# Unused matmuls in two attentions' first batches, and a feed-forward's rounding and normalisation on other engines

## What was changed

In L2's attention TensorE issues 14 matmuls (bf16, 128x128 by 128x512) whose result nobody uses before it transposes the first group's x, 8 before its first projection of context keys, and 3 before each other projection of that group. In L3's attention it issues 4 at the start, 8 after the output bias, 12 ahead of the first key projection, where the wait for constants now stands, and 3 before the group's query and value projections. In L2's feed-forward GpSimd normalises x, in a loop that is written out; ScalarE rounds h, with a scale and a bias of its own; the clips at -128 and 127 are gone, of x and of h, and the steps behind read the rounded value directly.

```diff
--- before.py
+++ after.py
@@ -86,6 +86,19 @@
         part(i, turns - 1, False)
     for i in range(lag * (lanes - 1)):
         part(i, turns, False)
+
+
+def unrolled(eng, turns, lanes, places, steps):
+    lag = places // lanes
+    for i in range(places + min(steps), places * (turns + 1) + lag * (lanes - 1)):
+        turn, i = i // places - 1, i % places
+        for l in sorted(range(lanes), key=lambda l: (i - lag * l) % places):
+            place = (i - lag * l) % places
+            own_turn = turn if i >= lag * l else turn - 1
+            if place in steps and 0 <= own_turn < turns:
+                steps[place](own_turn, l)
+            if place - places in steps and 0 <= own_turn + 1 < turns:
+                steps[place - places](own_turn + 1, l)
 
 
 PHASES = range(8)
@@ -1263,7 +1276,13 @@
                                    start=True, stop=True)
                 mm.then_inc(s.front_w, 1)
 
+            def keep_warm(times):
+                for _ in range(times):
+                    pe.matmul(t_ps[:, 0, :], m.identb[:], m.maskneg[:, 0:512], start=True, stop=True)
+
             def project(job, n):
+                if n == 0:
+                    keep_warm({"xt": 14, "kca": 8}.get(job, 3))
                 if job == "xt":
                     transpose_x(n)
                 elif job in ("kxa", "kxb"):
@@ -1693,11 +1712,16 @@
 
         @block.tensor
         def _(pe):
+            def keep_warm(times):
+                for _ in range(times):
+                    pe.matmul(t_ps[:, 0, :], m.identb[:], m.maskneg[:, 0:512], start=True, stop=True)
+
+            keep_warm(4)
             pe.wait_ge(s.bv, 1)
             pe.matmul(tail[:, 0:D], bv_all[:], m.wo3[:], start=True, stop=False)
             pe.matmul(tail[:, 0:D], m.ones_row[:], m.rows[:, m.row_bo3, :], start=False, stop=True
                       ).then_inc(s.tail_w, 1)
-            pe.wait_ge(s.const, 44)
+            keep_warm(8)
 
             def front_free(what):
                 if front_at[what]:
@@ -1711,6 +1735,9 @@
                 mm.then_inc(s.front_w, 1)
 
             def project_k(n, st):
+                if n == 0 and st == 0:
+                    keep_warm(12)
+                    pe.wait_ge(s.const, 44)
                 front_free((("ka", "kb")[st], n))
                 cols = slice(GROUP * SC * n, GROUP * SC * (n + 1))
                 pe.matmul(front[:, 0:GROUP * SC], wk[:, st, :], m.ct[:, cols], start=True, stop=False)
@@ -1718,10 +1745,14 @@
                           ).then_inc(s.front_w, 1)
 
             def project_q(n, st):
+                if n == 0:
+                    keep_warm(3)
                 front_free((("qa", "qb")[st], n))
                 pe.matmul(front[:], wq[:, st, :], xt[n % 2][:], start=True, stop=True).then_inc(s.front_w, 1)
 
             def project_v(n):
+                if n == 0:
+                    keep_warm(3)
                 front_free(("v", n))
                 for l in range(GROUP):
                     b = GROUP * n + l
@@ -2078,7 +2109,7 @@
     PLACES = 16
     ROUND = 1.5 * 2 ** 23
     s = semaphores(nc, ctx, "f2", "lr wsum wsum_ps wmean wclip wscale wr1 wr2 wq wg stats mv var_eps rstd xn mx clip rcp qs dq xa "
-                   "xb xq xt_ps xt gu_ps sg h hmx hclip hrcp hqs hdq ha hb hq ht_ps ht y_ps x")
+                   "xq xt_ps xt gu_ps sg h hmx hclip hrcp hqs hdq ha hq ht_ps ht y_ps x")
 
     def nth(turn, lane):
         return turn * LANES + lane + 1
@@ -2094,7 +2125,7 @@
         wsum, wmean, wscale = sb("wsum", [128, 3]), sb("wmean", [128, 3]), sb("wscale", [128, 3])
         wdg = sb("wdg", [128, 1])
         ones = sb("ones", [128, 128])
-        less_round = sb("less_round", [128, 1])
+        less_round, plus_round = sb("less_round", [128, 1]), sb("plus_round", [128, 1])
         lane = [Names(
             stats=sb(f"stats{l}", [S, 6]), mv=sb(f"mv{l}", [S, 2]), var_eps=sb(f"var{l}", [S, 1]),
             rstd=sb(f"rstd{l}", [S, 1]), xn=sb(f"xn{l}", [S, D]), mx=sb(f"mx{l}", [S, 2]), clip=sb(f"clip{l}", [S, 2]),
@@ -2144,12 +2175,17 @@
         @block.scalar
         def _(act):
             def integers_x(t, l):
-                act.wait_ge(s.xb, nth(t, l))
-                act.activation(lane[l].xq[:], lane[l].xn[:], ACT.Identity, bias=less_round[:]).then_inc(s.xq, 1)
+                act.wait_ge(s.xa, nth(t, l))
+                act.activation(lane[l].xq[:], lane[l].xa[:], ACT.Identity, bias=less_round[:]).then_inc(s.xq, 1)
+
+            def round_h(t, l):
+                act.wait_ge(s.hqs, nth(t, l))
+                act.activation(lane[l].sg[:], lane[l].h[:], ACT.Identity, bias=plus_round[:], scale=lane[l].qs[:, 1:2]
+                               ).then_inc(s.ha, 1)
 
             def integers_h(t, l):
-                act.wait_ge(s.hb, nth(t, l))
-                act.activation(lane[l].hq[:], lane[l].h[:], ACT.Identity, bias=less_round[:]).then_inc(s.hq, 1)
+                act.wait_ge(s.ha, nth(t, l))
+                act.activation(lane[l].hq[:], lane[l].sg[:], ACT.Identity, bias=less_round[:]).then_inc(s.hq, 1)
 
             def copy_xt(t, l):
                 act.wait_ge(s.xt_ps, nth(t, l))
@@ -2164,20 +2200,26 @@
                 act.wait_ge(s.ht_ps, nth(t, l))
                 act.copy(lane[l].ht[:], ps_b[l][:, 0:FC * S].rearrange("p (c n) -> p c n", c=FC)).then_inc(s.ht, 1)
 
-            act.wait_ge(s.lr, 1)
+            act.wait_ge(s.lr, 2)
             staggered(act, TURNS, LANES, PLACES, {
-                -1: integers_x, 0: copy_xt, 1: silu, 8: integers_h, 9: copy_ht})
+                -1: integers_x, 0: copy_xt, 1: silu, 7: round_h, 8: integers_h, 9: copy_ht})
 
         @block.gpsimd
         def _(pool):
             pool.memset(less_round[:], -ROUND).then_inc(s.lr, 1)
+            pool.memset(plus_round[:], ROUND).then_inc(s.lr, 1)
             pool.memset(ones[:], 1.0).then_inc(s.wsum, 1)
 
             def root_ln(t, l):
                 pool.wait_ge(s.var_eps, nth(t, l))
                 inverse_root(pool, lane[l].rstd[:], lane[l].var_eps[:], m, s.rstd)
 
-            staggered(pool, TURNS, LANES, PLACES, {-7: root_ln})
+            def normalise(t, l):
+                pool.wait_ge(s.rstd, nth(t, l))
+                pool.tensor_scalar(lane[l].xn[:], m.x[:, bass.ds((t * LANES + l) * D, D)], lane[l].mv[:, 0:1],
+                                  lane[l].rstd[:], ALU.subtract, ALU.mult).then_inc(s.xn, 1)
+
+            unrolled(pool, TURNS, LANES, PLACES, {-7: root_ln, -6: normalise})
 
         @block.vector
         def _(dve):
@@ -2202,11 +2244,6 @@
             def stats(t, l):
                 token_stats(dve, m, s, lane[l], t * LANES + l, nth(t, l))
 
-            def normalise(t, l):
-                dve.wait_ge(s.rstd, nth(t, l))
-                dve.tensor_scalar(lane[l].xn[:], m.x[:, bass.ds((t * LANES + l) * D, D)], lane[l].mv[:, 0:1],
-                                  lane[l].rstd[:], ALU.subtract, ALU.mult).then_inc(s.xn, 1)
-
 
             def maximum(t, l):
                 dve.wait_ge(s.xn, nth(t, l))
@@ -2230,11 +2267,6 @@
                 dve.wait_ge(s.qs, nth(t, l))
                 dve.tensor_scalar(lane[l].xa[:], lane[l].xn[:], lane[l].qs[:, 0:1], ROUND, ALU.mult, ALU.add
                                   ).then_inc(s.xa, 1)
-
-            def clip_x(t, l):
-                dve.wait_ge(s.xa, nth(t, l))
-                dve.tensor_scalar(lane[l].xn[:], lane[l].xa[:], ROUND - 128, ROUND + 127, ALU.max, ALU.min
-                                  ).then_inc(s.xb, 1)
 
             def hidden(t, l):
                 dve.wait_ge(s.dq, nth(t, l))
@@ -2259,16 +2291,6 @@
                 dve.wait_ge(s.hrcp, nth(t, l))
                 dve.tensor_scalar(lane[l].qs[:, 1:2], lane[l].rcp[:, 1:2], 127.0, None, ALU.mult).then_inc(s.hqs, 1)
 
-            def round_h(t, l):
-                dve.wait_ge(s.hqs, nth(t, l))
-                dve.tensor_scalar(lane[l].sg[:], lane[l].h[:], lane[l].qs[:, 1:2], ROUND, ALU.mult, ALU.add
-                                  ).then_inc(s.ha, 1)
-
-            def clip_q(t, l):
-                dve.wait_ge(s.ha, nth(t, l))
-                dve.tensor_scalar(lane[l].h[:], lane[l].sg[:], ROUND - 128, ROUND + 127, ALU.max, ALU.min
-                                  ).then_inc(s.hb, 1)
-
             def residual(t, l):
                 xb = m.x[:, bass.ds((t * LANES + l) * D, D)]
                 dve.wait_ge(s.hdq, nth(t, l))
@@ -2276,8 +2298,8 @@
                 dve.scalar_tensor_tensor(xb, ps[l][:, 1, 0:D], lane[l].dq[:, 2:3], xb, ALU.mult, ALU.add).then_inc(s.x, 1)
 
             staggered(dve, TURNS, LANES, PLACES, {
-                -7: stats, -6: normalise, -5: maximum, -4: clip, -3: scale, -2: round_x, -1: clip_x,
-                3: hidden, 4: maximum_h, 5: clip_h, 6: scale_h, 7: round_h, 8: clip_q, 12: residual})
+                -7: stats, -5: maximum, -4: clip, -3: scale, -2: round_x,
+                3: hidden, 4: maximum_h, 5: clip_h, 6: scale_h, 12: residual})
 
 
 @sublayer
```

## The program it belongs to

```python
def _L2_ffn_ref(x, w_gate, w_up, w_down):          # 128 -> 512 -> 128
    def _weight_quant(w):
        scale = 1.0 / jnp.clip(jnp.mean(jnp.abs(w)), 1e-05)
        wq = jnp.clip(jnp.round(w * scale), -1.0, 1.0) / scale
        return w + jax.lax.stop_gradient(wq - w)
    def _act_quant(x):
        scale = 127.0 / jnp.clip(jnp.max(jnp.abs(x), axis=-1, keepdims=True), 1e-05)
        xq = jnp.clip(jnp.round(x * scale), -128.0, 127.0) / scale
        return x + jax.lax.stop_gradient(xq - x)
    def _bitlinear(x, w):
        return jnp.einsum('bsi,oi->bso', _act_quant(x), _weight_quant(w))
    gate = jax.nn.silu(_bitlinear(x, w_gate))
    up = _bitlinear(x, w_up)
    return _bitlinear(gate * up, w_down)
...
    x = x + jnp.tanh(g_xattn[2]) * _L2_xattn_ref(_layernorm(x, axis=-1), ctx_1024, ...)
    x = x + jnp.tanh(g_ffn[2]) * _L2_ffn_ref(_layernorm(x, axis=-1), L2_ffn_w_gate, L2_ffn_w_up, L2_ffn_w_down)
    x = x + jnp.tanh(g_xattn[3]) * _L3_xattn_ref(_layernorm(x, axis=-1), ctx_1024, mask, ...)
```

## The kernel as it stood

| | before |
|---|---|
| median of 3 runs | 2908.97 us |
| profiled execution: its own time, its span | 2918.4 us, 2916.7 us |
| TensorE matmul busy | 2441.4 us (84%) |
| VectorE busy | 1632.1 us (56%) |
| ScalarE busy | 1255.0 us (43%) |
| GpSimd busy | 568.2 us (19%) |
| mean granted TensorE clock | 0.904 |

### Profiler output for the unedited kernel

One profiled execution on the slowest core, in us unless ns is written; L12 is line 12 of the kernel. 1 busy time (PEld: TensorE's weight loads), 2 busy tenths in 40 slices (PEclk: granted clock), 3 DMA queues, 4 the chain that ended last, 5 costly groups with the idle time before them and its releaser, 6 DMA issues. The chain is left out here.

```text
span 2916.7 us, 49063 instructions
## 1 busy us (share of the span) xinstructions
PE 2441.4 (84%) x18594; PEld 1694.0 (58%) x18594; DVE 1632.1 (56%) x4551; ACT 1255.0 (43%) x2498; POOL 568.2 (19%) x682
## 2 busy tenths in 40 slices
PE   5999999499899998998899996999999454888461
PEld 2777777477778777777566663455555122556341
DVE  4999999545455444547656653444543794454401
ACT  3676676345554555436323321333333452444130
POOL 2444444000000000002000003322221114210324
PEclk9999999799999999999999996899999555999576
DMA  2000000200000000001000000000000002000122
GB/s 80 4 3 2 3 3 1 96 1 0 0 0 0 0 0 0 0 11 51 1 1 1 0 1 11 1 2 1 2 2 2 1 0 65 2 2 2 42 63 69
DMA packets 36031, 38.23 MB, mean 13 GB/s; under 512 B 5488, under 2 KB 29872, under 8 KB 35248
## 3 DMA queue, kind: packets, MB, share of 16 engines
q1 hardware_dynamic: 28160, 23.34, 2.5%
q10 hardware_dynamic: 5680, 8.75, 1.0%
q0 software_dynamic: 2048, 4.20, 0.5%
HBM read 27.88 MB, written 8.39 MB: 12 GB/s over the span
## 5 line engine op out<-in xcount | busy, mean ns | idle before, releaser
L133 POOL TENSOR_TENSOR f_rstd<-f_var,minus_half 128x1 f32<-128x1 f32 (+1 forms) x136 | 79.2, 600 | 1045.8 <-DVE f_var L115 820.3
L1574 DVE TENSOR_REDUCE a_low<-a_s 128x4 f32<-128x820 f32 x128 | 129.5, 1011 | 243.9 <-PE a_s L1294 243.9
L755 DVE SCALAR_TENSOR_TENSOR f_hh<-f_ps,f_bu,f_hg 128x256 f32<-128x256 f32 x256 | 111.3, 479 | 166.6 <-ACT f_hg L639 166.6
L639 ACT ACTIVATE f_hg<-f_ps,f_bg 128x256 f32<-128x256 f32 x256 | 106.9, 471 | 206.8 <-PE f_ps L581 206.7
L1049 ACT ACTIVATE f_silu<-f_up 128x512 f32<-128x512 f32 x128 | 76.4, 597 | 237.4 <-PE f_up L997 237.2
L1125 DVE TENSOR_TENSOR f_hid<-f_silu,f_up 128x512 f32<-128x512 f32 x128 | 87.8, 687 | 117.0 <-ACT f_silu L1049 110.0
L590 PE MATMUL f_ps<-f_hh,f_wd 128*128 128x256 f32 x512 | 133.0, 382 | 16.4 <-DVE f_hh L755 16.4
L996 PE MATMUL f_up<-f_xt,f1w_w 128*128 128x512 f32 x256 | 135.8, 613 | 8.7 <-DVE f_hid L1125 8.6
L1006 PEld LDWEIGHTS f_y<-f1w_w,f_hid 128*128 128x128 f32 x1024 | 123.1, 192 | 26.8 <-issue 26.8
L581 PE MATMUL f_ps<-f_sl_all,f_wg 128*128 128x256 f32 x512 | 133.1, 382 | 5.8 <-ACT f_t_all L635 5.8
L997 PE MATMUL f_up<-f_xt,f1w_w 128*128 128x512 f32 x256 | 133.4, 603 | 0.0
(11 more groups left out here) (448 smaller groups left out, 6016.3 us busy)
## 6 DMA issues: line engine op xcount, KB each, us to landing
f1w_w<-in_L_ffn_W ACTq DMA_DIRECT2D x3, 1024.0 KB, 8.5
a_c<-in_ctx SPq DMA_DIRECT2D x64, 38.5 KB
f_wg<-in_L_ffn_Wg SPq DMA_DIRECT2D x1, 2048.0 KB, 9.6
f_wu<-in_L_ffn_Wu SPq DMA_DIRECT2D x1, 2048.0 KB, 14.0
f3w_w<-in_L_ffn_w ACTq DMA_DIRECT2D x1, 2048.0 KB, 8.0
f_rows_in<-f_zeros SPq DMA_DIRECT2D x4, 512.0 KB, 4.0
f_rows<-f_rows_in SPq DMA_DIRECT2D x8, 256.0 KB, 4.9
f_rows_out<-f_rows SPq DMA_DIRECT2D x8, 256.0 KB, 2.3
```

Of the source, the lines that this page charges most:

```text
L133: pool.tensor_tensor(out, in_, m.minus_half[0:in_.shape[0], 0:n], ALU.pow).then_inc(done, 1)
L639: ge = act.activation(hg[e % 2][:, c, :], gate_ps[e % 2][:, c, :], ACT.Gelu, bias=bg[:, e, c:c + 1])
L755: mul = dve.scalar_tensor_tensor(hh[k][:, c, :], up_ps[k][:, c, :], bu[:, e, c:c + 1], hg[k][:, c, :], ALU.add, ALU.mult)
L1574: dve.tensor_reduce(low_g, s_ps[:, :, 0:2 * SK].rearrange("p g (j n) -> p g j n", j=PAIR), AX.X, ALU.max, negate=True).then_inc(s.mx, 1)
```

## Timing with the edit

Run time went down by 1.2%.

| | before | after |
|---|---|---|
| median | 2909.26 us (4 runs, 2908.95 to 2913.53) | 2872.86 us (4 runs, 2871.42 to 2877.88) |
| profiled execution's span | 2916.7 us | 2870.7 us |
| mean granted TensorE clock | 0.904 | 0.923 |
| TensorE / VectorE / ScalarE / GpSimd busy | 2441 / 1632 / 1255 / 568 us | 2421 / 1595 / 1274 / 594 us |

The ratio of the medians is 0.9875, 95% interval 0.9858 to 0.9892: the changed kernel is 36.4 us faster.

What follows compares the result with a forecast made beforehand. It took VectorE to set the L2 feed-forward's pace, and half-clock TensorE to weigh on both attentions' first batches. Gains of 13 us (feed-forward), 13 (L2's attention) and 6 (L3's) took 2909 to 2877 us, range 2856 to 2895.

Steps and rivals of the forecast that it cites:

- Who sets the feed-forward's period: L2 feed-forward: VectorE falls to some 3.3 us, ScalarE's passes and waits make 4.10 us per batch; gain 13 us over 32.
- a like row: L2 feed-forward: ScalarE's added pass over 128x512 was taken to cost the 724 ns of line L2152.
- four VectorE instructions: L2 feed-forward, per batch: rounding of h (478 ns), clips of x and h, and normalisation leave VectorE.
- The clock in L2's first batches: L2's attention: fillers in waits raise TensorE's clock from 0.50; some 13 us gained, part hidden behind other engines.
- a bound of 25: L2's attention, first batches: at full clock TensorE's share would halve, at most 25 us.
- L3's first batches: Start of L3's attention: fillers raise TensorE's clock from 0.50, some 6 us gained.
- bound of 8 us: L3's attention, one 20 us stretch with TensorE busy 16.7 us: full clock would halve its share.
- The feared side: Clock doesn't rise, fillers delay projections some 15 us, ScalarE exceeds 4.5 us per batch: 2925 us; chance of slower 0.03.

## Afterwards

### Why the prediction was right, and where its steps were off

The forecast was 2877 us in a range of 2856 to 2895 us; the kernel took 2872.9 us, 36.4 us less than before. Three parts were added up, 13 us in L2's feed-forward, 13 in L2's attention and 6 in L3's.

**The main cause** is in L2's feed-forward: VectorE, on which its period rested, has fewer instructions per batch, and a batch goes from 4.53 to 4.00 us. With that part of the change alone the kernel took 2892.1 us, 17.4 us less than before, and in the traces the stage went from 163.9 to 145.9 us. The matmuls whose result nobody uses (fillers) bring the other 19.2 us. In the traces of the kernels with and without them, 20.0 us apart, 12.7 lie in L2's stretch from the first transpose to the first product with v, 2.6 in the later part of L2's attention (425.4 against 428.0 us) and 4.3 in the start of L3's. The 2.6 us were in no forecast. With the fillers in L2's attention alone the kernel took 2899.4 us, 10.1 us less than before, and its later part 427.3 us; another kernel with all of L2's fillers took 427.8. So it isn't shown that the fillers bring them.

**Who sets the feed-forward's period.** The step said that VectorE hands the period to ScalarE, whose five passes, one more, and two waits for TensorE set it. It held: after the change VectorE is busy for 3.14 us per batch (some 3.3 were forecast) and waits 0.75 us per batch for silu, and ScalarE has no idle time but 0.38 and 0.57 us behind TensorE, which stayed at half clock (1.2 GHz). The size was off: 4.10 us was forecast, 4.00 measured. The added pass was taken as 0.72 us from a like row. Its own row says 0.82, but the copy before it runs 0.11 us into it, and it runs 0.10 us into the next pass, so ScalarE's busy time grew by only 61.04 / 20 - 2.43 = 0.62 us per batch. The period before was 4.53 us and not 4.50. So a gain of 0.40 us was forecast per batch and 0.53 came, 17 us over 32 batches where 13 were expected.

**What in it gave the gain.** The forecast counted four VectorE instructions as removed and left open that fewer would do. With only the two clips left out, and normalisation and rounding still on VectorE, the stage took 145.2 us, no more than the 145.9 of the full change, at 4.03 us per batch. With only the two moves, normalisation to GpSimd and rounding of h to ScalarE, and the clips kept, it took 154.1 us, 9.8 less than before: either part gains alone, but on top of the missing clips the moves add nothing. VectorE's round without clips is 4.03 us and ScalarE's round with one more pass is 4.00, so once the clips are gone, the moves only change the engine that limits, from VectorE to ScalarE. (VectorE's 4.03 hold some 0.15 us of waiting for GpSimd's inverse root, which ends 0.03 us before VectorE's normalisation starts.) The normalisation takes 0.80 us on GpSimd and took 0.35 on VectorE, and nothing waits for it in the steady part. The whole kernel without the clips took 2896.7 us, 4.6 more than with the moves too; the traces put 4.0 us of that far behind the stage, in code that is the same in both, and its cause stays open.

**The clock in L2's first batches.** The step took 13 us from a bound of 25, because part is hidden behind the other engines and because the clock would fall again at the first batch's scores. The trace shows both. Projections ran at full clock (1.12 instead of 2.07 us), and at 1792 us the clock fell, just where the scores wait 1.2 us for maxima. Over the stretch the kernel's own matmuls were busy 35.0 us instead of 51.6 (fillers, 7.4 us, not counted), 16.6 less, while the stretch took 52.7 us instead of 65.4, 12.7 less; so some 4 us were hidden. That fillers were needed in the later waits too was not in the forecast: with 22 fillers at the start but none between the projections the clock was back at 0.50 after two waits of 1.3 and 1.7 us, the stretch took 65.1 us and the kernel 2886.4 us, 13.5 us more than with all, some 3 of which the traces put behind the stretch.

**L3's first batches.** Forecast 6 us, measured 4.4. This term was the one too large. Until the key bias has landed TensorE isn't what this stretch waits for: VectorE's first use of the bias comes 22.4 us after the feed-forward's end both before (2433.21 to 2455.64) and after (2391.27 to 2413.62). So 24 of the fillers, ahead of it, can't bring anything, and their clock is lost in waits of 4.2 and 6.2 us: without them the kernel took 2872.4 us, the same. All of the gain lies behind that point, 22.2 to 17.9 us. The forecast's bound of 8 us was of that part, but it took the full clock for all of it, and both query projections behind the bias still ran at half (2.08 and 2.07 us); the first work at full clock is the projection of the values, 10 us behind the bias (1.04 us, before 1.99).

**The feared side** was a clock that doesn't rise, with fillers in the way by 15 us, and a ScalarE that waits for GpSimd's normalisation. It didn't come. At full clock three fillers took 0.81 us and fitted the waits of L2. In L3, at half clock, three took 1.39 to 1.49 us, and the only projection that they put off is that of the values, by some 0.2 us. ScalarE never waited for GpSimd in the feed-forward's steady part.

The Trainium skill says in "TensorE: Matmul & The Clock Gate", section "Wait — 56ns, not 53.3ns?", that matmuls of 512 columns follow one another in 426.7 ns cold and 215.7 ns warm. The trace agrees: three fillers at half clock in L3 took 1.49 us together, and three at full clock in L2 0.81 us, with one matmul's own latency in each.

### What to carry to other kernels

Before work is moved to another engine, take it away in part and see what the next limit is: here two clips less on VectorE gave all 18 us of the stage, and moving two further instructions to ScalarE and GpSimd on top gave none, because ScalarE's round with the added pass, waits included, was 4.00 us where VectorE's without the clips was 4.03.

Here unused matmuls paid only where TensorE's duration was on the path and they stood in the waits right before the work that they are for: those ahead of a long wait for a DMA did nothing, and 22 at the start were worth nothing without three in each later wait. For an added pass, the sum of a round wants what it adds from start to start on both sides, and not its duration: here 0.62 us for a row of 0.82.

### What the runs showed of the hardware beyond what was expected

The same fillers and the same code of L2's attention met a different clock in the traces of three kernels that differ elsewhere. From the first transpose to the first product with v they took 52.7 us (the changed kernel), 53.7 (L2's fillers alone) and 58.6 (without L3's early fillers). In all three the clock fell in the first batch's scores. In the last it also fell once among the projections, with every filler in place; the pair that takes 1.12 us in the other two took 1.84:

```profile
1778.23 1.84 PE L1259 MATMUL a_front<-a_xt,a_wk 128*128 128x512 f32 x2 [0.55 <-DVE a_km L1582]
```

In the first trace the four score matmuls were back at 0.96 us at 1806.2 us; in the last they still took 1.73 us at 1821.6 and were back at 0.96 only at 1828.8 us. The windows of the last trace (its last columns are clock, DMA share and GB/s):

```profile
1768.00:1788.00 20.00, 15.97 (x59) 6.77 (x61) 6.49 (x17) 2.38 (x4) 19.26 (x33) 0.91 0.00 0
1788.00:1808.00 20.00, 17.13 (x79) 6.85 (x80) 6.58 (x8) 2.19 (x3) 3.97 (x7) 0.60 0.00 1
1808.00:1828.00 20.00, 18.60 (x150) 8.71 (x153) 8.43 (x18) 5.57 (x7) 7.91 (x11) 0.54 0.00 1
```

and those of the changed kernel:

```profile
1788.00:1808.00 20.00, 16.24 (x75) 6.17 (x72) 7.42 (x9) 2.71 (x3) 3.63 (x7) 0.66 0.00 1
1808.00:1828.00 20.00, 18.06 (x206) 9.45 (x207) 10.50 (x23) 7.49 (x10) 9.76 (x13) 0.91 0.00 1
```

TensorE was busy 18.6 and 18.1 of the last 20 us, once at 0.54 and once at 0.91. The Trainium skill says in "TensorE: Matmul & The Clock Gate", section "What's actually happening", that the point of the rise varies from run to run of one kernel; these traces agree, and the rise differs by some 20 us. That accounts for most of one outlier: the traced execution of the kernel without L3's early fillers took 2880.0 us where its three others took 2871.1 to 2872.6, and its stretch is 5.9 us longer than the changed kernel's. Whether the spread of the other kernels' runs has the same cause wasn't traced.
